# LayerNorm multiplies moved to ScalarE, one weight load requested later, attention steps cut to kept blocks

### What does this kernel compute?

```python
x = x + _L0_attn_ref(_layernorm(x, axis=-1), ...)   # Mamba-2 chunked scan, out @ out_proj_w.T
x = x + _L0_ffn_ref(_layernorm(x, axis=-1), ...)    # 8 experts, linear, top-2 gates
x = x + _L1_attn_ref(_layernorm(x, axis=-1), ...)   # 16 heads, ALiBi:
    # scores = q k / sqrt(64) - slope[h] * |i - j|;  softmax;  @ v;  @ Wout + bout
    # slope[h] = 2 ** (-h / 2) for 16 heads
x = x + _L1_ffn_ref(_layernorm(x, axis=-1), ...)    # gelu(x U1 V1 + b1) U2 V2 + b2
# _layernorm(x) = (x - m) / jnp.sqrt(v + eps), over 1024 features, no scale, no shift
```

### What does the change do?

The product of LayerNorm moves from VectorE to ScalarE as `x * rstd + (-mean * rstd)`; VectorE makes the two columns. ScalarE's order in each LayerNorm changes with it: a tile's normalising stands two tiles ahead of its evacuation. The load of `opw` is issued behind slice 8 instead of slice 3 of the input projection. In attention each step carries the range `lo:hi` of its kept queries, in blocks of 128, and scores, exponential, product and the matmuls with v go over it alone; the step on the diagonal block `kt == 4 * qc` comes first in each unit and covers all 512 queries.

```diff
 def attention_steps():
...
-            for kt in range(16):
-                gap = max(0, kt * 128 - (qc * 512 + 511), qc * 512 - (kt * 128 + 127))
-                if slopes[2 * p + 1] * gap < 200.0:
-                    steps.append((p, qc, kt))
+            for kt in [4 * qc] + [k for k in range(16) if k != 4 * qc]:
+                kept = [qb for qb in range(4)
+                        if slopes[2 * p + 1] * (128 * abs(4 * qc + qb - kt) - 127) < 200.0]
+                if kept:
+                    assert kt != 4 * qc or len(kept) == 4
+                    steps.append((p, qc, kt, 128 * kept[0], 128 * kept[-1] + 128))
...
-        def dve_normalise(dve, n, g, src, dst):
+        def dve_scale(dve, n, g):
+            sl = slice(2 * g, 2 * g + 2)
             dve.wait_ge(l_sq[n], g + 1)
-            dve.reciprocal(rstd[:, 2 * g:2 * g + 2], sd[:, 2 * g:2 * g + 2])
-            dve.drain()
-            for i in (2 * g, 2 * g + 1):
-                if i >= 2:
-                    dve.wait_ge(l_tp[n], i - 1)
-                dve.tensor_scalar(dst[:, i % 2, :], src(i), mv[:, i, 0:1], rstd[:, i:i + 1],
-                                  ALU.subtract, ALU.mult).then_inc(l_nm[n], 1)
+            dve.reciprocal(rstd[:, sl], sd[:, sl])
+            dve.drain()
+            dve.scalar_tensor_tensor(nbias[:, sl], mv[:, sl, 0], -1.0, rstd[:, sl],
+                                     ALU.mult, ALU.mult).then_inc(l_rs[n], 1)
+
+        def act_normalise(act, n, i, src, dst):
+            act.wait_ge(l_rs[n], i // 2 + 1)
+            if i >= 2:
+                act.wait_ge(l_tp[n], i - 1)
+            act.activation(dst[:, i % 2, :], src, AF.Identity, bias=nbias[:, i:i + 1],
+                           scale=rstd[:, i:i + 1]).then_inc(l_nm[n], 1)
...
+        def act_ln_tiles(act, n, dst):
+            for tt in range(NT):
+                if tt % 2 == 1:
+                    act_root(act, n, tt // 2)
+                    if tt >= 3:
+                        for i in range(tt - 3, min(tt - 1, NT - 3)):
+                            act_normalise(act, n, i, xres[:, i, :], dst)
+                if tt >= 5:
+                    act_evac_ln(act, n, tt - 5)
+
+        def act_ln_tail(act, n, i, dst):
+            act_evac_ln(act, n, i)
+            if i + 2 < NT:
+                act_normalise(act, n, i + 2, xres[:, i + 2, :], dst)
...
         def act_layer0(act):
-            for g in range(9):
+            for g in range(10):
                 if g < 8:
                     act_root(act, 0, g)
-                if g >= 1:
-                    act_evac_ln(act, 0, 2 * g - 2)
-                    act_evac_ln(act, 0, 2 * g - 1)
+                if 1 <= g < 9:
+                    for i in (2 * g - 2, 2 * g - 1):
+                        act_normalise(act, 0, i, xs[:, i % 6, :], ln_tm)
+                if g >= 2:
+                    act_evac_ln(act, 0, 2 * g - 4)
+                    act_evac_ln(act, 0, 2 * g - 3)
...
-                if m == 3:
+                if m == 8:
                     pool.dma_start(out=opw[:], in_=W["opw"]).then_inc(opw_ld, 16)
...
-                        ins = pe.matmul(pS2[i % 2][:, h * 512:(h + 1) * 512],
+                        ins = pe.matmul(pS2[i % 2][:, h * 512 + lo:h * 512 + hi],
...
-                    pe.matmul(pY[0:65, 0:512], vt[:, p % 2, kt, 0:65], eS[:, j % 4, 0:512],
-                              start=first, stop=last)
+                    pe.matmul(pY[0:65, lo:hi], vt[:, p % 2, kt, 0:65], eS[:, j % 4, lo:hi],
+                              start=first, stop=last, skip_group_check=True)
```

More of the change, by code:

```diff
@@ L225 @@
 U_LAST = {}
-for _i, (_p, _qc, _kt) in enumerate(STEPS):
+for _i, (_p, _qc, _kt, _lo, _hi) in enumerate(STEPS):
     U_FIRST.setdefault(4 * _p + _qc, _i)
@@ L318, in build_program @@
         rstd = co("rstd", [128, NT], F32)
+        nbias = co("nbias", [128, NT], F32)
         cw = co("cw", [128, 24, 4], F32)
@@ L417, in build_program @@
         l_sq = [sem("l_sq%d" % i) for i in range(4)]
+        l_rs = [sem("l_rs%d" % i) for i in range(4)]
         l_nm = [sem("l_nm%d" % i) for i in range(4)]
@@ L788, in act_layer0 @@
             act_unit(act, ("tY", NPAIR - 1, 1))
[L789 to L794, removed]
+            act_ln_tiles(act, 1, ln_tm1)
         def dve_layer0(dve):
@@ L806, in dve_layer0 @@
                 if g >= 1:
-                    dve_normalise(dve, 0, g - 1, lambda i: xs[:, i % 6, :], ln_tm)
+                    dve_scale(dve, 0, g - 1)
             dve.wait_ge(w_ld, 80)
@@ L927, in dve_layer0 @@
                 if tt % 2 == 1 and tt >= 3:
-                    dve_normalise(dve, 1, tt // 2 - 1, lambda i: xres[:, i, :], ln_tm1)
-            dve_normalise(dve, 1, 7, lambda i: xres[:, i, :], ln_tm1)
+                    dve_scale(dve, 1, tt // 2 - 1)
+            dve_scale(dve, 1, 7)
         def evacuated(n):
@@ L994, in act_experts @@
                 if kind == "p" and e == 0 and v in (2, 4, 6, 8, 10):
-                    act_evac_ln(act, 1, NT - 6 + v // 2)
+                    act_ln_tail(act, 1, NT - 6 + v // 2, ln_tm1)
                 if kind == "p" and e == 0 and v == 32:
@@ L1055, in dve_experts @@
                         if v % 2 == 1 and v >= 3:
-                            dve_normalise(dve, 2, v // 2 - 1, lambda i: xres[:, i, :], ln_tm2)
+                            dve_scale(dve, 2, v // 2 - 1)
                     continue
@@ L1075, in dve_experts @@
                     dve_gates(dve, v - 16)
-            dve_normalise(dve, 2, 7, lambda i: xres[:, i, :], ln_tm2)
+            dve_scale(dve, 2, 7)
         def act_apply(act):
[L1079 to L1084, removed]
+            act_ln_tiles(act, 2, ln_tm2)
             for i in range(NT - 5, NT):
-                act_evac_ln(act, 2, i)
+                act_ln_tail(act, 2, i, ln_tm2)
         def sp_layers(sp):
@@ L1224, in pe_attention @@
                 if i < NSTEP:
-                    p, qc, kt = STEPS[i]
+                    p, qc, kt, lo, hi = STEPS[i]
                     if i == U_FIRST[4 * p]:
@@ L1231, in pe_attention @@
                         hb = h * 64
-                        ins = pe.matmul(pS2[i % 2][:, h * 512:(h + 1) * 512],
+                        ins = pe.matmul(pS2[i % 2][:, h * 512 + lo:h * 512 + hi],
                                         qk[hb:hb + 64, p % 2, 1, kt * 128:(kt + 1) * 128],
-                                        qk[hb:hb + 64, p % 2, 0, qc * 512:(qc + 1) * 512],
+                                        qk[hb:hb + 64, p % 2, 0, qc * 512 + lo:qc * 512 + hi],
                                         start=True, stop=True, tile_position=(hb, 0))
@@ L1240, in pe_attention @@
                     j = i - 3
-                    p, qc, kt = STEPS[j]
+                    p, qc, kt, lo, hi = STEPS[j]
                     u = 4 * p + qc
@@ L1248, in pe_attention @@
                     first, last = j == U_FIRST[u], j == U_LAST[u]
-                    pe.matmul(pY[0:65, 0:512], vt[:, p % 2, kt, 0:65], eS[:, j % 4, 0:512],
-                              start=first, stop=last)
-                    pe.matmul(pY[:, 512:1024], vt[:, p % 2, kt, 64:192],
-                              eS[:, j % 4, 512:1024], start=first,
-                              stop=last).then_inc(pv_mm, 1)
+                    pe.matmul(pY[0:65, lo:hi], vt[:, p % 2, kt, 0:65], eS[:, j % 4, lo:hi],
+                              start=first, stop=last, skip_group_check=True)
+                    pe.matmul(pY[:, 512 + lo:512 + hi], vt[:, p % 2, kt, 64:192],
+                              eS[:, j % 4, 512 + lo:512 + hi], start=first, stop=last,
+                              skip_group_check=True).then_inc(pv_mm, 1)
         def act_attention(act):
@@ L1259, in act_attention @@
                     act.wait_ge(pv_mm, i - 3)
-                act.activation(eS[:, i % 4, :], pS2[i % 2][:, :], AF.Exp).then_inc(sc_ex, 1)
+                p, qc, kt, lo, hi = STEPS[i]
+                act.activation(eS[:, i % 4, :].rearrange("p (h c) -> p h c", h=2)[:, :, lo:hi],
+                               pS2[i % 2][:, :].rearrange("p (h c) -> p h c", h=2)[:, :, lo:hi],
+                               AF.Exp).then_inc(sc_ex, 1)
         def dve_inverse(dve, u):
@@ L1279, in dve_attention @@
                     off = qc * 512 - kt * 128 + 1920
-                    es = eS[:, i % 4, :].rearrange("p (h c) -> p h c", h=2)
-                    dve.tensor_tensor(es, es, toep[:, p % 2, :, off:off + 512],
+                    es = eS[:, i % 4, :].rearrange("p (h c) -> p h c", h=2)[:, :, lo:hi]
+                    dve.tensor_tensor(es, es, toep[:, p % 2, :, off + lo:off + hi],
                                       ALU.mult).then_inc(sc_al, 1)
@@ L1402, in dve_wo @@
                 if tt % 2 == 1 and tt >= 3:
-                    dve_normalise(dve, 3, tt // 2 - 1, lambda i: xres[:, i, :], ln_tm3)
-            dve_normalise(dve, 3, 7, lambda i: xres[:, i, :], ln_tm3)
+                    dve_scale(dve, 3, tt // 2 - 1)
```

(4 more changed lines are left out.)

### What did one profiled run look like?

How to read it: one execution, slowest core, us unless ns; L and a number is a source line. 1 busy time by engine, 2 the same in 40 slices (tenths; PEclk the granted TensorE clock), 3 DMA queues, 4 the chain that set the end, 5 groups by cost and what they waited for, 6 DMA issues and landing times.

```text
span 2708.7 us, 38004 instructions; the slowest of 8 cores (2693.9 to 2708.7 us)
## 1 busy us (share of the span) xinstructions
PE 2551.4 (94%) x13350; PEld 1115.4 (41%) x13350; DVE 1612.6 (60%) x2061; ACT 859.8 (32%) x1058; POOL 264.4 (10%) x268
## 2 busy tenths in 40 slices
PE   2899997999999999999999999998999999988798
PEld 1455553444444444444444444443323233323343
DVE  5455556674554736547365463776778777777712
ACT  2455551300000000000000000012768787774365
POOL 0000000000000000000000000002111111113700
PEclk9999997999999999999999999999999999999999
DMA  7111143393672837639185481814121021123302
GB/s 176 16 20 21 22 67 125 63 153 65 113 136 44 153 53 129 121 62 154 34 145 105 77 152 28 148 40 127 55 63 50 22 59 55 45 46 89 72 40 86
DMA packets 50051, 218.64 MB, mean 81 GB/s; under 512 B 15616, under 2 KB 15760, under 8 KB 31696
## 3 DMA queue, kind: packets, MB, share of 16 engines
q0 software_dynamic: 24192, 156.30, 33.9%
q1 hardware_dynamic: 24960, 59.83, 6.7%
q10 hardware_dynamic: 720, 0.09, 0.0%
HBM read 359.64 MB, written 12.85 MB: 138 GB/s over the span
## 4 chain that ended last, share of the span: by engine, by line
PE 80%; DVE 8%; DVEq 3%; issue 3%; ACT 3%; DMA 2%; SPq 0%; ACTq 0%
PE pY L969 11%; PE pG L969 11%; PE pR L969 11%; PE pY L950 5%; PE pR L950 5%; PE pG L950 5%; PE pR L495 4%; PE pY L1249 3%; PE pS L1191 3%; PE pY L1251 3%; PE pT L1191 3%; PE pR L501 2%; PE pR L1232 2%; PE pY L1482 2%; PE pG L1232 2%
## 5 line engine op out<-in xcount | busy, mean ns | idle before, releaser
L1281 DVE TENSOR_TENSOR eS<-eS,toep 128x1024 bf16<-128x1024 bf16 x456 | 350.2, 780 | 130.6 <-ACT eS L1260 129.6
L969 PE MATMUL pY<-wout,win 128*128 128x512 bf16 x1368 | 324.7, 380 | 2.8 <-DVE xres L923 2.8
L969 PE MATMUL pG<-wout,win 128*128 128x512 bf16 x1368 | 324.6, 380 | 0.0
L969 PE MATMUL pR<-wout,win 128*128 128x512 bf16 x1360 | 321.5, 379 | 0.0
L1260 ACT ACTIVATE eS<-pR 128x1024 bf16<-128x1024 f32 x228 | 234.5, 1028 | 80.2 <-PE pR L1232 80.1
L1260 ACT ACTIVATE eS<-pG 128x1024 bf16<-128x1024 f32 x228 | 234.5, 1028 | 57.3 <-PE pG L1232 57.2
L1072 DVE TENSOR_TENSOR wacc<-pR,wacc 128x1024 f32<-128x1024 f32 x128 | 156.7, 1225 | 90.4 <-PE pR L969 90.3
L1072 DVE TENSOR_TENSOR wacc<-pG,wacc 128x1024 f32<-128x1024 f32 x128 | 156.7, 1225 | 89.2 <-PE pG L969 88.9
L1249 PE MATMUL pY<-eS,vt 128*65 128x512 bf16 x456 | 178.8, 392 | 30.7 <-DVE stB L1295 19.0
L1072 DVE TENSOR_TENSOR wacc<-pY,wacc 128x1024 f32<-128x1024 f32 x128 | 156.7, 1225 | 80.7 <-PE pY L969 80.5
L969 PEld LDWEIGHTS pY<-wout,win 128*128 128x128 bf16 x1368 | 134.1, 98 | 164.8 <-issue 4.6
(11 more groups left out here) (228 smaller groups left out, 3235.6 us busy)
## 6 DMA issues: line engine op xcount, KB each, us to landing
win<-w_in POOLq DMA_DIRECT2D x64, 1024.0 KB, 10.3
wout<-w_outT POOLq DMA_DIRECT2D x64, 1024.0 KB, 14.8
toep<-toep SPq DMA_DIRECT2D x8, 1984.0 KB, 9.8
xs<-x SPq DMA_DIRECT2D x16, 512.0 KB, 4.0
xres<-x SPq DMA_DIRECT2D x4, 2048.0 KB, 20.6
invb<-inv SPq DMA_DIRECT2D x64, 128.0 KB, 2.9
out<-xres SPq DMA_DIRECT2D x16, 512.0 KB, 2.6
ipw<-ipw POOLq DMA_DIRECT2D x24, 256.0 KB, 3.8
```

The lines of the kernel that those rows point to most:

```text
L969: ins = pe.matmul(acc[n % 3][:, nh * 512:(nh + 1) * 512], win[c % 3][:, a, dt * 128:(dt + 1) * 128], wout[c % 3][:, a, nh * 512:(nh + 1) * ...
L1281: dve.tensor_tensor(es, es, toep[:, p % 2, :, off:off + 512], ALU.mult).then_inc(sc_al, 1)
```

### How long did it take before?

| what | value |
|---|---|
| three timed runs | 2709.9, 2755.1, 3112.9 us |
| the profiled execution's own time | 2710.3 us |
| its span, slowest core (cores: 2693.9 to 2708.7) | 2708.7 us |
| TensorE busy | 2551.4 us (94%) |
| VectorE busy | 1612.6 us (60%) |
| ScalarE busy | 859.8 us (32%) |
| GpSimd busy | 264.4 us (10%) |
| granted TensorE clock, mean by core | 0.983 to 0.986 |

### What was predicted before the run?

Loads, then VectorE, were taken to bound the first LayerNorm, TensorE attention and the experts. -10 - 14 - 7 - 1 + 8 = -24 us from 2710 us gave 2686 us, range 2668 to 2714 us.

### Did it help?

Faster: a run takes 1.0% less time than it did.

The changed kernel takes 2685.7 us, the median of five runs; the kernel before took 2710.4 us on the same chip. The ratio is 0.990, with a 95% interval of 0.9879 to 0.9922: 1.0% faster, 24.7 us. In some executions one die, or both, run at a lower clock; ratios leave these out, and where the profiled one was such, only cores 4 to 7 are read (the kernel with narrow GpSimd adds) or only the times (attention's steps alone).

A forecast was written before the change was run, and what follows sets the result against it.

The forecast's parts named there:

- first LayerNorm -10: Start of the kernel: later weight load (6 us) plus normalising taken off VectorE (some 5 us), together about 10 us gained.
- attention -14: Attention: 84 blocks dropped from the first three pairs, up to 18 us; 14 us counted because of the denominators' wait.
- layer 1's output projection -7: Layer 1's output projection: the normalisings' stretching on VectorE beside GpSimd's adds should vanish on ScalarE, about 7 us gained.
- layer 0's output projection -1: Layer 0's output projection: bound by TensorE, so no change beyond 1 us; entered in the sum as -1.
- the LayerNorms' ends +8: LayerNorms' ends: normalising and evacuation in one ScalarE line, five more passes before attention, three before FFN, about 8 us lost.
- The experts' 1226 us: Experts: 1226 us of nearly full TensorE, claimed to stay untouched by the change.
- the load 6 us: First LayerNorm's first half, bound by loads: requesting the out-projection weights later was put at 6 us gained.
- the move to ScalarE 5: First LayerNorm's second half, bound by VectorE: 4.3 us per pair against 5.3 us, some 5 us over eight pairs.
- the row at 32.28 us: First LayerNorm: VectorE said to idle for loads of x until 32.28 us, before the third pair of tiles is in.
- 0.212 us per block: Attention: each dropped block worth 4 x 128 columns, one full matmul of 0.212 us; 84 blocks up to 18 us.
- the wait that was to eat them: Attention's first pair: chain waits 7.47 us on a store of the denominators, not shrinking with blocks; 18 us cut to 14.

### Why was the prediction right, and which of its terms were not?

**The total.** 2686 us was forecast, with 2668 to 2714 us as the range, and 2685.7 us measured, 24.7 us under the kernel before. The hit is partly luck. Of the five terms (first LayerNorm -10, attention -14, layer 1's output projection -7, layer 0's output projection -1, the LayerNorms' ends +8) attention, the ends and layer 0's projection were off, and they cancel; the first came out near 10 though both of its parts were wrong.

**The main cause.** Two parts carry the gain. With the load of the output-projection weights moved alone, the first input-projection matmul came at 62.6 instead of 75.1 us and the cores ended 13.8 us earlier. With all 512 columns put back in the attention steps of the changed kernel, the cores ended 10.5 us later. The LayerNorm products on ScalarE, alone, brought 2.3 us (ratio 0.9971, interval 0.994 to 1.0002, so not clear of none). The three add to 26.6 us; 24.4 us is what the cores' spans differ by. All these are from the spans of one profiled execution each; the ratios of whole runs are too wide to split the gain (23 us with an interval of 12 to 34 for the load alone, 13 us with 5 to 21 for the attention steps alone). The rest stayed as forecast: the last seven of the eight experts took 1216.5 us in both kernels. (The experts' 1226 us in the prediction fit no line of the stages, where all eight take 1344 us.)

**The first LayerNorm: forecast 10 us, 8.6 measured, and split wrongly.** The prediction gave the load 6 us and the move to ScalarE 5. The load is worth 12.5 us, and ScalarE costs 3 to 4: with the products moved alone this LayerNorm ended 3.2 us later than before, and with both parts 3.9 us later than with the load alone. Two steps failed. The first took the load's worth as a share of the waiting; but VectorE could only work on from the third tile's arrival (the row at 32.28 us is the third tile's, not the third pair's, as the prediction had it), so all of its work moved forward with it. On core 5 its first normalising started at 24.89 instead of 36.03 us, and the first input-projection matmul came 11.3 us sooner (12.5 as the median). The load of 2 MB stood in the way: it took 27.3 us to land, and from 16 to 33 us the core's DMA engines were busy all the time (share 1.01).

The second step compared paces and left out the end. By its own figures the move was worth 8 us (5.3 less 4.3 us over eight pairs), not 5. ScalarE's four passes took what was priced, 4.1 us (2.28 for the two normalisings, 0.9 for each evacuation), and the root 0.2; but ScalarE also waits up to 0.6 us a pair for TensorE's transposes, so a pair came every 4.76 us at best, not every 4.3 (VectorE needed 5.26). That pace did gain: with the products moved alone the seventh pair started at 66.19 us, where VectorE started it at 67.91 (core 5). From there VectorE needs 7.1 us to the first input-projection matmul, since a pair without statistics comes 2.2 us after the one before and ScalarE evacuates beside it. ScalarE has four normalisings and six evacuations to do in one line, and needs 12 us: 5 us lost, against 1.7 gained. The later LayerNorms gained, though, so it is the place that decides.

What this cost to the end of the kernel isn't settled. With this one product back on VectorE the lead of 4.5 us held to the first attention score, and was 0.9 us at the end; the ratios, 0.9894 and 0.990, can't tell the two apart. What was lost on the way lies where the granted clock was lower: in attention's sixth unit it fell on six cores of eight (five in the changed kernel), and over layer 1's output projection it was 0.976 as the median of the cores, against 0.997. Whether that was chance isn't known.

**Attention: forecast 14 us, 9.7 measured for the columns.** The form was right (columns dropped where TensorE is the limit, less what a wait eats), the price was not. The prediction took four times 128 columns for a full matmul, 0.212 us per block. The two heads' score matmuls overlap: they start 3 ns apart, and the pair holds TensorE for 0.32 us at 512 columns and 0.17 at 128. So a block (128 queries of one step) is worth 0.16 us and all 84 are worth 13.4 us, not 18. The Trainium skill states the overlap in "TensorE: Matmul & The Clock Gate", Part 3 (Packing small matmuls): matmuls on different rows of the array run concurrently, starting some 4 ns apart. This case's trace agrees on the overlap and the start, but the pair costs 0.32 us against 0.216 us for one matmul of 128 rows and the same columns. The surplus of 0.1 us is the same at 128 columns, so dropping columns doesn't save it.

Of the 13.4 us, 3.7 us are missing, and the wait that was to eat them took next to nothing directly: it works through the clock. It comes in the sixth unit, where 9 blocks were dropped: VectorE stands there for the denominators, which go to DRAM and back at the pace of the transfers (8.70 and 5.75 us in the chain), and TensorE behind it, for 2.2 to 3.8 us with all columns and 3.0 to 5.2 us without. Where the granted clock stays full, the unit still gained all that its blocks are worth: 20.33 us with all columns (median of six cores) and 18.85 without (three cores), 1.5 us. On the other cores, two with all columns and five without, the clock falls behind the wait, and the unit takes 22.7 and 22.8, and 20.4 to 22.5 us. So the medians of all cores, 20.41 and 20.46 us, show no gain. The unit's window on core 4 with all columns, then on cores 4 and 5 of the changed kernel (the granted clock is the third number from the end):

```profile
1943.96:1964.36 20.40, 17.20 (x86) 5.78 (x87) 14.56 (x22) 13.21 (x14) 3.98 (x4) 1.00 0.59 165
```

```profile
1934.90:1953.73 18.83, 15.85 (x88) 5.78 (x87) 12.17 (x22) 10.86 (x14) 4.42 (x3) 1.00 0.63 170
1938.61:1960.44 21.83, 18.05 (x88) 6.10 (x87) 13.32 (x22) 10.86 (x14) 5.11 (x5) 0.84 0.58 154
```

On cores at the full clock the twelve units with dropped blocks gained 11.4 us together. The other 2 us are missing in the last unit of each of the three pairs (0.26, 0.53 and 0.56 us, where six blocks should give 0.96) and in the tenth unit (nothing for three blocks); this wasn't taken apart. How much of the stretch the order of the steps or chance makes isn't known either: it shrank by 12.3 us in the whole change, and kernels with the old steps were 1.4 to 2.1 us shorter there than the kernel before too.

**Layer 1's output projection: forecast 7 us, 7.7 measured, and the reason holds.** With GpSimd's adds beside it cut to 32 columns, and VectorE's work left as it was, a pair of normalisings took 1.54 us instead of up to 5.66 us and the stage 67.2 to 68.9 us instead of 76.2 to 80.5 us on the same cores. So VectorE was held up by GpSimd's adds, and the move to ScalarE takes the large operation out of their way. Part of the gain comes through the clock: over this stage it was 0.96 of full before and 0.997 after (medians of the cores), which is worth some 3 of the 7.7 us, an estimate that takes the time at half clock as half lost. The small one that stayed still pays, timeline of the kernel after, VectorE, core 5:

```profile
2475.62 0.40 DVE L467 SCALAR_TENSOR_TENSOR nbias<-mv,rstd 128x2 f32<-128x2 f32 x1
...
2490.32 1.88 DVE L467 SCALAR_TENSOR_TENSOR nbias<-mv,rstd 128x2 f32<-128x2 f32 x1
2492.13 1.21 DVE L1421 TENSOR_TENSOR xres<-pG,xres 128x1024 f32<-128x1024 f32 x1
```

Two columns that take 0.16 us elsewhere took 1.88 us, while the sum out of PSUM stands at 1.21 us as ever. The Trainium skill, "SBUF — State Buffer", section "SBUF: two separate sides", states that VectorE and GpSimd share one pair of ports as an exclusive lock, held for a whole instruction, for which a VectorE operation contends if it has two SBUF inputs or runs in a two-port mode. The trace agrees for two inputs from SBUF (1.88 against 0.16 us) and for the add out of PSUM (1.21 us, unchanged). The normalising has one tensor as input; in which mode it ran no run here shows.

**The ends of the LayerNorms: forecast 8 us lost, 5.3 measured** (1.7 and 1.6 us ahead of attention, 2.0 us in the FFN). The reason given, more passes in one line, holds for the first 1.7 us: in the chain before attention each transpose waits for the product in front of it, and the last four tiles' start within 6.2 us, where they started within 3.2 us before (the wait ahead of them is 1.4 us shorter). TensorE's rows of the kernel after, core 7:

```profile
1836.61 1.01 PE L482 MATMUL pT<-ident,ln_tm 128*128 128x128 bf16 x8 [5.15 <-ACT lnT L488]
1838.76 1.01 PE L482 MATMUL pS<-ident,ln_tm 128*128 128x128 bf16 x8 [1.14 <-ACT ln_tm L474]
1840.80 1.01 PE L482 MATMUL pT<-ident,ln_tm 128*128 128x128 bf16 x8 [1.03 <-ACT ln_tm L474]
1842.84 1.01 PE L482 MATMUL pS<-ident,ln_tm 128*128 128x128 bf16 x8 [1.03 <-ACT ln_tm L474]
```

The next 1.6 us are the clock's, which the prediction didn't count: the first eight QKV matmuls came every 0.216 us before, 1.72 us in all on every core, and take 3.1 to 3.4 us after, with a granted clock of 0.50 to 0.64 over their first 4 us. Core 5 before, then core 7 after:

```profile
1858.58 1.89 PE L1191 MATMUL pT<-lnT,wq 128*128 128x512 bf16 x8 [1.88 <-ACT lnT L478]
```

```profile
1845.37 3.51 PE L1211 MATMUL pT<-lnT,wq 128*128 128x512 bf16 x8 [1.52 <-ACT lnT L488]
```

The 2.0 us in the FFN weren't taken apart.

**What was left out.** "No change beyond 1 us" was forecast around layer 0's output projection; that stage and the first expert gained 1.8 and 3.4 us (2.5 and 2.5 us with the LayerNorms alone), and the scan lost 2.1 us. The step that failed is that TensorE alone bound layer 0's output projection: VectorE had next to no idle time there before. Now it has no normalisings between the sums that TensorE waits for, and the wait at the end is shorter. Core 5 before, then after:

```profile
504.22 3.40 PE L969 MATMUL pY<-wout,win 128*128 128x512 bf16 x8 [2.79 <-DVE xres L923]
```

```profile
496.56 1.89 PE L994 MATMUL pY<-wout,win 128*128 128x512 bf16 x8 [1.14 <-DVE xres L948]
```

The first expert starts behind this wait, and its 3.4 us are the clock's: with the granted clock full throughout it took 121.1 us in both kernels (one core before, five after). The other cores took 1.7 us more after and mostly 3.4 before, which is half the time that their clock stood at the lower level there. Of the scan's 2.1 us some 1.3 lie in its first 16 matmuls (6.5 instead of 5.2 us, medians): more of them take 0.43 us instead of 0.22, though the profile's granted clock reads full there. The rest wasn't taken apart.

### What carries over to other kernels?

Ask of an early, large transfer that nothing needs for hundreds of microseconds (this one was wanted at 435 us and issued at 5 us) what it stands in front of: here it was worth more than moving a whole pass to a mostly idle engine. When a pass moves to another engine, compare not only the paces, but walk through the last tiles, where everything left stands in one line: here the pace gained 1.7 us and the end lost 5. When a stage gains less or more than its work explains, compare the granted clock core by core behind its waits: a median over cores at two clock levels can hide the gain. When an operation of VectorE takes two to three times its usual time in one stage, look at what GpSimd does in those microseconds.

### What did the runs show of the hardware?

- GpSimd's adds of 1024 columns stretched VectorE's normalising from 1.54 us to as much as 5.66 us a pair, and a two-column operation from 0.16 to 1.88 us, but not the sums out of PSUM (1.21 us).
- Two matmuls of 64 rows each on the two halves of the array, 512 columns, hold TensorE for 0.32 us, where one of 128 rows holds it for 0.216 us; at 128 columns 0.17 and 0.055 us. They start 3 ns apart.
- A gap of 2.8 to 3.1 us at the experts' start was followed by eight matmuls in 2.39 to 3.57 us on seven cores and in 1.89 us on one; a gap of 1.1 us by 1.89 us on all eight. The windows of core 2 (columns as in the windows of the kernel after above) show the granted clock: 0.76 of full over 7 us before, a mean of its two levels of 1.2 and 2.4 GHz, and full after. First before, then after:

```profile
499.00:506.00 7.00, 6.71 (x30) 3.07 (x32) 3.37 (x8) 3.17 (x4) 0.00 (x0) 0.76 1.02 208
```

```profile
493.00:501.00 8.00, 6.86 (x44) 3.48 (x42) 3.48 (x9) 4.60 (x7) 1.07 (x2) 1.00 0.69 105
```

- ScalarE's product of 1024 float32 columns with a bias and a scale from SBUF takes 1.14 us from start to start, an evacuation of 1024 bf16 columns out of PSUM 0.90 us (56.79 to 57.69, core 7 after).
